# Sparse graph attention with residual norm: neighbour rows added up on TensorE, ELU and norm on ScalarE, the last twelve tiles in pairs

## What was changed

- The five gathered rows of each row are multiplied by their weights in place by one VectorE instruction per batch (`weights`), and TensorE adds them up with an identity as the stationary matrix, in the same PSUM sum as the compacted rows (`product`, now tile by tile between the chunks).
- VectorE takes only the reciprocal of the denominator (`inverse`). ScalarE computes the exponential and the positive part from PSUM with that scale (`elu`); VectorE joins them with the residual and takes the statistics with bn_stats and bn_aggr (`joined`); ScalarE applies the norm and stores (`normed`), but for the last two tiles, which VectorE norms and SyncE stores (`scaled`).
- Tiles 52 to 61 go as five pairs, 62 and 63 alone, and the steps of these seven batches are placed one by one. The gathers wait for the products of the group two before.
- Most tiles of the epilogue have two buffers, the last piece of the adjacency comes as two DMAs, and the gathers have six semaphores in place of four.

In the diff, long runs of removed lines are left out where the functions above show them.

```diff
@@ -51,16 +51,21 @@
-    batches = [list(range(TG * g, TG * g + TG)) for g in range(NG - 1)]
-    batches += [[NT - 4, NT - 3], [NT - 2], [NT - 1]]
+    FOURS = NG - 3
+    batches = [list(range(TG * g, TG * g + TG)) for g in range(FOURS)]
+    batches += [[t, t + 1] for t in range(TG * FOURS, NT - 2, 2)] + [[NT - 2], [NT - 1]]
     NB = len(batches)
     group = [b[0] // TG for b in batches]
     local = [slice(b[0] % TG, b[0] % TG + len(b)) for b in batches]
     size = [len(b) for b in batches]
     latest = [b[-1] for b in batches]
-    mine = [sum(size[k] for k in range(n % 4, n + 1, 4)) for n in range(NB)]
-    parts = [[t for t in (b[:2], b[2:]) if t] for b in batches]
-    part_at = [sum(len(p) for p in parts[:n]) for n in range(NB)]
+    SN = 6
+    mine = [sum(size[k] for k in range(n % SN, n + 1, SN)) for n in range(NB)]
+    def shares(n, k):
+        return local[k].start < local[n].stop and local[n].start < local[k].stop
+    before = [max((k for k in range(n) if shares(n, k)), default=-1) for n in range(NB)]
...
@@ -299,6 +306,15 @@
...
+        def sum_den(n):
+            ts, g2 = local[n], group[n] % 2
+            if size[n] == TG:
+                return (psum[:, 5:7, 0:2 * FV].rearrange("p b (t f) -> p b t f", f=FV)[:, :, :, F:FV],
+                        den[:, g2].rearrange("p (b t) o -> p b t o", b=2))
+            bank = psum[:, 0 if n == NB - 1 else 5 + ts.start // 2, 0:size[n] * FV]
+            return bank.rearrange("p (t f) -> p t f", f=FV)[:, :, F:FV], den[:, g2, ts, :]
...
@@ -313,11 +329,22 @@
                 slot = m % RA
                 if m >= RA:
                     sp.wait_ge(s_mask, DS * (m - RA + 1))
-                sp.dma_start(adj_ring[:, slot].rearrange("p q i -> p (q i)"), adj_t[m]).then_inc(s_adj[slot], 16)
+                if m < NT * DC - 1:
+                    sp.dma_start(adj_ring[:, slot].rearrange("p q i -> p (q i)"), adj_t[m]).then_inc(s_adj[slot], 16)
+                else:
+                    sp.dma_start(adj_ring[:, slot, 0:CJ].rearrange("p q i -> p (q i)"), adj_t[m][:, 0:CJ * P]
+                                 ).then_inc(s_adj[slot], 16)
+                    sp.dma_start(adj_ring[:, slot, CJ:DJ].rearrange("p q i -> p (q i)"), adj_t[m][:, CJ * P:DJ * P]
+                                 ).then_inc(s_adj_last, 16)
+            for n in range(NB - 2, NB):
+                sp.wait_ge(s_ylast, n - NB + 3)
+                sp.dma_start(out_rows[:, batches[n][0]:batches[n][-1] + 1, :], y_out[:, group[n] % 2, local[n], :]
+                             ).then_inc(s_out[group[n] % 2], 16)
...
@@ -374,19 +401,19 @@
                 k = group[n] % 2
                 pool.wait_ge(s_idx, 2 * n + 2)
                 if group[n] >= 2:
-                    pool.wait_ge(s_acc, group[n] - 1)
+                    pool.wait_ge(s_prod, sum(1 for g in group if g <= group[n] - 2))
...
@@ -399,26 +426,44 @@
         def _(act):
             def sign(n):
                 m = n // DS
-                act.wait_ge(s_adj[m % RA], m // RA * 16 + 16)
+                if n == NT * CH - 1:
+                    act.wait_ge(s_adj_last, 16)
+                else:
+                    act.wait_ge(s_adj[m % RA], m // RA * 16 + 16)
                 if n >= RM:
...
-            def exp_h(n):
-                act.wait_ge(s_neg, n + 1)
-                nc.scalar.activation(expd[:, local[n], :], neg[:, local[n], :], ACT.Exp).then_inc(s_exp, 1)
+            def elu(n):
+                g2 = group[n] % 2
+                act.wait_ge(s_inv, 2 * n + 2)
+                for t in range(local[n].start, local[n].stop):
+                    nc.scalar.activation(expd[:, g2, t, :], sum_at(n, t)[:, 0:F], ACT.Exp, scale=rden[:, g2, t, 0:1])
+                    op = nc.scalar.activation(agg[:, g2, t, :], sum_at(n, t)[:, 0:F], ACT.Relu,
+                                              scale=rden[:, g2, t, 0:1])
+                op.then_inc(s_elu, 1)
             def sqrt_var(n):
+                ts, g2 = local[n], group[n] % 2
                 act.wait_ge(s_var, n + 1)
-                nc.scalar.activation(sdev[:, local[n], :], vsum[:, local[n], :], ACT.Sqrt, bias=eps_sb[:, :]
+                nc.scalar.activation(sdev[:, g2, ts, :], moments[:, g2, ts, 1:2], ACT.Sqrt, bias=eps_sb[:, :]
                                      ).then_inc(s_sd, 1)
-            def store(n):
+            def normed(n):
+                g2 = group[n] % 2
+                act.wait_ge(s_shift, n + 1)
+                if out_stores(n):
+                    act.wait_ge(s_out[g2], 16 * out_stores(n))
+                for t in range(local[n].start, local[n].stop):
+                    op = nc.scalar.activation(y_out[:, g2, t, :], res[:, g2, t, :], ACT.Identity,
+                                              bias=shift[:, g2, t, 0:1], scale=rstd[:, g2, t, 0:1])
+                op.then_inc(s_y, 1)
                 act.wait_ge(s_y, n + 1)
-                act.dma_start(out_rows[:, batches[n][0]:batches[n][-1] + 1, :], y_out[:, group[n] % 2, local[n], :]
-                              ).then_inc(s_out[group[n] % 2], 16)
+                act.dma_start(out_rows[:, batches[n][0]:batches[n][-1] + 1, :], y_out[:, g2, local[n], :]
+                              ).then_inc(s_out[g2], 16)
...
             for it in range(NT):
-                for n in range(it * CH, it * CH + CH):
...
+                for c in range(CH):
+                    if it * CH + c >= 6:
+                        sign(it * CH + c)
+                    for b in range(FOURS):
+                        if (it, c) == (latest[b] + 8, 1):
+                            elu(b)
+                        if (it, c) == (latest[b] + 9, 3):
+                            sqrt_var(b)
+                        if (it, c) == (latest[b] + 10, 1):
+                            normed(b)
...
+            elu(NB - 4)
+            normed(NB - 5)
+            elu(NB - 3)
+            elu(NB - 2)
+            elu(NB - 1)
+            sqrt_var(NB - 4)
+            sqrt_var(NB - 3)
+            sqrt_var(NB - 2)
+            sqrt_var(NB - 1)
+            normed(NB - 4)
+            normed(NB - 3)
...
@@ -696,99 +751,78 @@
...
-            def spreads(n):
+            def weights(n):
                 T, ts, g2 = size[n], local[n], group[n] % 2
                 tiles = slice(batches[n][0], batches[n][-1] + 1)
-                dve.wait_ge(s_near[n % 4], 16 * ND * mine[n])
+                dve.wait_ge(s_near[n % SN], 16 * ND * mine[n])
                 nc.vector.tensor_tensor(wgt_all[:, ts, :], found[:, g2, ts, 0:ND, FV],
                                         gam[:, tiles].unsqueeze(2).to_broadcast([P, T, ND]),
                                         ALU.max).then_inc(s_wall, 1)
-                dve.wait_ge(s_far[n % 4], 16 * mine[n])
+                dve.wait_ge(s_wall, n + 1)
+                nc.vector.tensor_tensor(wgt[:, ts, :], wgt_all[:, ts, :], near[:, g2, ts, :],
+                                        ALU.mult).then_inc(s_w, 1)
+                dve.wait_ge(s_w, n + 1)
+                nc.vector.tensor_tensor(found[:, g2, ts, 0:ND, 0:FV], found[:, g2, ts, 0:ND, 0:FV],
+                                        wgt[:, ts, :].unsqueeze(3).to_broadcast([P, T, ND, FV]),
+                                        ALU.mult).then_inc(s_mac, 1)
+            def spreads(n):
+                ts, g2 = local[n], group[n] % 2
+                dve.wait_ge(s_far[n % SN], 16 * mine[n])
                 dve.wait_ge(s_oe, 3 * n + 3)
                 nc.vector.tensor_tensor(over_w[:, ts], over_gam[:, g2, ts], found[:, g2, ts, ND, FV],
                                         ALU.max).then_inc(s_ow, 1)
-                dve.wait_ge(s_wall, n + 1)
-                nc.vector.tensor_tensor(wgt[:, ts, :], wgt_all[:, ts, :], near[:, g2, ts, :],
-                                        ALU.mult).then_inc(s_w, 1)
                 dve.wait_ge(s_ow, n + 1)
                 for t in range(ts.start, ts.stop):
-                    op = nc.vector.tensor_scalar(spread[:, t, :], iota_row[:, :], over[:, g2, t, 2:3],
+                    op = nc.vector.tensor_scalar(spread[:, g2, t, :], iota_row[:, :], over[:, g2, t, 2:3],
                                                  over_w[:, t:t + 1], ALU.is_equal, ALU.mult)
...
+            def inverse(n):
+                ts, g2 = local[n], group[n] % 2
+                whole, kept = sum_den(n)
+                dve.wait_ge(s_prod, n + 1)
+                nc.vector.tensor_scalar(kept, whole, TINY, None, ALU.max).then_inc(s_inv, 1)
+                dve.wait_ge(s_inv, 2 * n + 1)
+                nc.vector.reciprocal(rden[:, g2, ts, :], den[:, g2, ts, :]).then_inc(s_inv, 1)
+            def joined(n):
+                ts, g2 = local[n], group[n] % 2
+                dve.wait_ge(s_elu, n + 1)
+                nc.vector.scalar_tensor_tensor(out=agg[:, g2, ts, :], in0=expd[:, g2, ts, :], scalar=1.0,
+                                               in1=agg[:, g2, ts, :], op0=ALU.min, op1=ALU.add).then_inc(s_stat, 1)
```

(219 more changed lines are left out.)

126 lines of the change are left out of this document (43 added, 83 removed).

## The program it belongs to

```python
x = 0.0002279 + 0.9999 * jax.random.normal(..., (8192, 128), jnp.float32)
adj = jax.random.bernoulli(..., 0.000488281, (8192, 8192)).astype(jnp.int32)

Wh = h @ W
Wh1 = Wh @ a[:OUT_F, :]
Wh2 = Wh @ a[OUT_F:, :]
e = jax.nn.leaky_relu(Wh1 + Wh2.T, 0.2)
attention = jnp.where(adj > 0, e, jnp.float32(-9e15))
attention = jax.nn.softmax(attention, axis=1)
gnn = jax.nn.elu(attention @ Wh)
out = _layernorm(x + gnn, axis=-1)
```

## Baseline

| | |
|---|---|
| time, median of 3 runs | 803.27 us (802.48 to 803.3) |
| profiled execution, its own time | 803.41 us |
| its span | 801.7 us |
| busy PE, DVE, ACT, POOL | 273.9, 499.8, 566.8, 390.5 us |
| mean granted TensorE clock | 0.525 of full speed |
| moved by DMA | 299.50 MB, mean 374 GB/s |
| instructions PE, DVE, ACT, POOL | 5722, 2060, 373, 403 |

### One profiled run, no edit

One profiled execution on the slowest core, in us unless ns is written; L12 is line 12 of the kernel. 1 busy time (PEld: TensorE's weight loads), 2 busy tenths in 40 slices (PEclk: granted clock), 3 DMA queues, 4 the chain that ended last, 5 costly groups with the idle time before them and its releaser, 6 DMA issues.

```text
span 801.7 us, 15370 instructions
## 1 busy us (share of the span) xinstructions
PE 273.9 (34%) x5722; PEld 220.0 (27%) x5722; DVE 499.8 (62%) x2060; ACT 566.8 (71%) x373; POOL 390.5 (49%) x403
## 2 busy tenths in 40 slices
PE   5932324242332424242332424242332424242210
PEld 5821213131221313131221313131222313131200
DVE  5584245566747476566757476565757476478886
ACT  2895767777878677776868687777868687777222
POOL 1010767265472727365472727365472727366640
PEclk9955555555555555555555555555555555555555
DMA  8999999999999999999999999999999999995110
GB/s 345 427 426 428 414 406 404 415 411 407 417 407 420 406 418 407 408 412 407 414 408 414 407 403 405 411 400 406 401 409 394 409 408 394 402 394 189 30 34 27
DMA packets 35580, 299.50 MB, mean 374 GB/s; under 512 B 9386, under 2 KB 10938, under 8 KB 18608
## 3 DMA queue, kind: packets, MB, share of 16 engines
q1 hardware_dynamic: 20016, 272.77, 83.0%
q0 software_dynamic: 12896, 21.54, 7.8%
q10 hardware_dynamic: 2592, 4.20, 1.4%
HBM read 298.32 MB, written 8.45 MB: 383 GB/s over the span
## 4 chain that ended last, share of the span: by engine, by line
DMA 70%; ACT 10%; issue 9%; DVE 7%; PE 3%; ACTq 0%; DVEq 0%
DMA adj_ring<-adj_t 70%; ACT mask_ring L405 9%; DVE acc L729 2%; PE psum L997 1%; ACT x_turn L428 1%; PE psum L1038 1%; PE psum L984 0%; DVE pack_tmp L496 0%; DVE stats L762 0%; DVE pack_sum L499 0%; PE psum L1012 0%; DVE agg L743 0%; DVE agg L747 0%; DVE res L758 0%; DVE y_out L789 0%
## 5 line engine op out<-in xcount | busy, mean ns | idle before, releaser
L405 ACT ACTIVATE mask_ring<-adj_ring,half 128x2048 bf16<-128x2048 int32 x256 | 498.1, 1993 | 174.5 <-DMA adj_ring<-adj_t 172.7
L380 POOL DMA_INDIRECT vals<-table,nbr_i x320 | 320.6, 1002 | 312.5 <-DVE nbr_i L611 188.8
L1012 PE MATMUL psum<-pack,mask_ring 128*128 128x8 bf16 x4096 | 149.5, 169 | 427.6 <-ACT mask_ring L405 427.6
L1012 PEld LDWEIGHTS psum<-pack,mask_ring 128*128 128x128 bf16 x4096 | 128.9, 105 | 475.6 <-ACT mask_ring L405 475.3
L557 DVE MAX8 word<-psum 128x8 f32<-128x512 f32 x64 | 44.8, 699 | 250.4 <-PE psum L1012 250.4
L729 DVE SCALAR_TENSOR_TENSOR acc<-vals,wgt,acc 128x129 f32<-128x129 f32 x256 | 79.5, 351 | 4.7
L386 POOL DMA_INDIRECT vals<-table,over_i x64 | 64.2, 1002 | 23.3 <-issue 19.2
L562 DVE MAX8 word<-left 128x8 f32<-128x512 f32 x64 | 44.5, 695 | 2.2
L559 DVE MATCH_REPLACE8 left<-word,psum 128x512 f32<-128x512 f32 x64 | 43.6, 681 | 0.0
L1038 PE MATMUL psum<-vals,spread 128*128 128x129 f32 x128 | 33.9, 442 | 16.5 <-DVE spread L716 16.5
L1007 PE MATMUL psum<-bias_rhs,one_row 1*128 1x512 bf16 x64 | 38.1, 595 | 0.0
(11 more groups left out here) (135 smaller groups left out, 429.7 us busy)
## 6 DMA issues: line engine op xcount, KB each, us to landing
adj_ring<-adj_t SPq DMA_DIRECT2D x128, 2048.0 KB
vals<-table,nbr_i POOLq DMA_INDIRECT x320
table<-vals POOLq DMA_DIRECT2D x4, 1040.0 KB, 20.3
x_all<-x SPq DMA_DIRECT2D x8, 512.0 KB, 6.8
out<-y_out ACTq DMA_DIRECT2D x15, 256.0 KB
vals<-table,over_i POOLq DMA_INDIRECT x64, 6.9
out<-y_out ACTq DMA_DIRECT2D x1, 128.0 KB
out<-y_out ACTq DMA_DIRECT2D x2, 64.0 KB
```

The costliest lines, as they stand in the source:

```text
L380: nc.gpsimd.indirect_dma_start(out=found[:, k, t, s, :], out_offset=None, in_=table, in_offset=bass.IndirectOffsetOnAxis(ap=nbr_i[:, k, t, ...
L405: nc.scalar.activation(mask_ring[:, n % RM].rearrange("p q i -> p (q i)"), adj_ring[:, m % RA, n % DS * CJ:(n % DS + 1) * CJ].rearrange("p ...
L1012: op = nc.tensor.matmul(psum[:, it % 4, at:at + WJ], mask_ring[:, n % RM, q, :], pack[:, :], start=False, stop=True, skip_group_check=True)
```

## Timing with the edit

Change in run time: -1.5%.

The changed kernel took 789.68 us (median of four runs, 789.2 to 794.04) against 802.88 us of the kernel before in the same runs: a ratio of 0.9848, 95% interval 0.9813 to 0.9884. That is 13.2 us faster, about half of the 25 us forecast, and 0.7 us above the predicted range.

A forecast was written before the change was run, and what follows sets the result against it. Bounds: adjacency stream to about 739 us, then VectorE's tail, relieved until TensorE limits. Four tiles' products (12.5) from near 755 end at 768; plus 5.5 and store 5, span 778.5, timed 780, some 5 less if the clock rises; 778, range 767 to 789.

The forecast's parts named there:

- The stream ends where it did: Up to about 739 us: the adjacency stream still sets the time, its end unmoved; the last mask comes at 741.
- ScalarE's extra work is hidden: Steady state: some 3 us more ELU and norm on ScalarE per four tiles fit in its idle time.
- The rival that had the ring of adjacency pieces starved in every four-tile period: Stream: longer ScalarE and TensorE blocks among masks cost 2 us per period, 32 in all against 24 won; slower had 0.03.
- VectorE is the tail's limit and gets relief: Tail, 739.15 to 801.7 us: VectorE nearly without pause; sums of about 1.6 us per tile become one product, at most 0.9.
- Pairs bring the last gather from 773 to about 755: Tail: pairs leave tiles 60 to 63 for the end and gathers skip waiting for sums; last gather 773 to about 755.
- TensorE takes over as the limit: Tail from near 755: six fp32 products per tile at 0.52 us, 12.5 us for four tiles, ending at 768.
- a case worth 5 us: TensorE's products: longer runs of them may lift the granted clock from 0.5, for some 5 us less.
- The first term: End of the stream: the last words and their decoding end near 749 us, after the last mask at 741.

## Looking back

### Why the prediction was half right

The main cause of the measured outcome, 13.2 us where 25 were forecast: from VectorE's start on the words of the last tile to the end the kernel became 22.6 us shorter in the traces, with 21.9 us of work left for VectorE there instead of 43.0, but these last words came 8.5 us later, because the pairs' work was placed among the last masks on ScalarE, whose queue runs in order, and among the packings on TensorE. With that work moved out of the way (on ScalarE the ELUs, roots and norms of tiles 52 to 57 behind the last mask, but for the ELU of 52 and 53; on TensorE the products of tiles 52 to 55 two or three chunks later; on VectorE the joins and scalings that need them behind the last words) the last words came at 741.3 us instead of 755.2 and the kernel took 779.4 us.

- **"The stream ends where it did" is the step that failed.** The forecast took the steady state, where ScalarE is busy 75 of 100 us, as the measure for the tail's beginning as well, and had the last mask end at 741 us; it ended at 754.5. The data were there by about 736. Two waits held the masks and their packing: ScalarE's norms of tiles 52 to 55 waited 6.69 and 2.07 us for factors from VectorE (moving them alone gave 4.4 us), and TensorE's product of tile 52 waited 8.1 us for a PSUM bank with the packing behind it (moving the products of tiles 52 to 55 alone gave 1.9 us, which is not clear of the noise, and both moves together 6.6). The rest was the engines' own work for the pairs: moving ScalarE's remaining ELUs, roots and table loads together with VectorE's joins and scalings gave another 3.7 us (779.4 against 783.05). The two engines were not moved apart; by the traces the last words came 6.4 us earlier, 2.6 by ScalarE's masks and 3.8 by VectorE, which held them back once the waits were gone, and 3.1 of the 6.4 came back behind them. With all of it moved the last mask ended at 739.4 us, so the step holds where nothing stands in front of the masks.
- **ScalarE's extra work is hidden: true up to tile 58.** ScalarE went from 75.21 to 83.72 us in the 100 us from 500 on, with the DMA engines full, and tile 58 began 1.7 us earlier than before. The rival that had the ring of adjacency pieces starved in every four-tile period, for 811 us, did not come; its mechanism, blocks standing in order among the masks, did, in the last five tiles only, where each pair brings its own table loads and its factors are made behind words that wait for these masks. The Trainium skill, page "PSUM — Partial Sum Buffer", section "Engine vs sequencer instructions", says that the queues of ScalarE, VectorE and GpSimd are strictly first in, first out; the 6.69 us wait with six masks queued behind it agrees.
- **VectorE is the tail's limit and gets relief: right.** VectorE's one product over a tile's five weighted rows (645 columns) took 0.83 to 0.89 us (at most 0.9 was forecast). That of four tiles (2580 columns) took 2.85 us; before, their sums took some 6.3 (2.58 for eight of the ten instructions of each half). From the last words on, VectorE's work fell from 43.0 us to 27.3 with the new arithmetic and the old batches, and to 21.9 with the pairs.
- **Pairs bring the last gather from 773 to about 755: not as placed.** It was issued at 768.25, since it stands in a row behind late words; with the work moved out of the way it was issued at 759.2. With the old batches and the new arithmetic the kernel took 789.18 us, no more than the full change: its last words were 12.4 us earlier and its rest 13.6 us longer. So, as placed, the pairs were worth nothing net; with the masks unblocked they and the placing were worth some 10 us.
- **TensorE takes over as the limit: in part, and its term was over-sized.** The last four tiles' products were to take 12.5 us at 0.52 us per fp32 product. Three took 5.8 us in a row (765.83 to 771.65) and the last 1.6, 7.4 in all: from the start of one tile to the next, the first took 2.7 us, the second 1.6 and the third 1.5. It was not the limit throughout: it waited 2.55 us before the first and 1.57 us before the last for VectorE's weighted rows. The granted clock was 0.81 from 760 to 780 us; the forecast had named this as a case worth 5 us and left it out of the sum.
- **The sum again, by spans:** the forecast was 778.5, measured 787.6, 9.1 more. The last words and their decoding ended near 761.6 instead of 749 (+12.6); from there to the first product took 4.2 instead of 6 (-1.8); the products up to the last one's end, 9.0 instead of 13 (-4.0); from there to the end 12.8 instead of 10.5 (+2.3). The first term carries the miss; the others together took 3.5 us off it. That the kernel with the work moved came within 2 us of the forecast (779.4 against 778) is partly luck: its span has the products 3.7 us shorter than forecast and the two stretches around them 3.7 us longer.

What stays open: the parts of the arithmetic (the product in place, the sums on TensorE, the ELU on ScalarE, the split last piece) were not separated. The run with the old batches holds them all. Nor was ScalarE's share of the last 3.7 us separated from VectorE's.

### What to carry to other kernels

When work moves to an engine whose average load leaves room, read the order of its queue in the last stage as well: an instruction that waits for a result made from data still behind it in the same queue stops the whole pipeline, however idle the engine is on average. Here the same arithmetic in another order was worth 10.3 us, four fifths of what the change itself won. After each such move, look again which engine came last: here, with both waits gone, it was VectorE, which began the last words 4.4 us after they were ready. A finer batch at the end shortens the drain (here from 46.1 us behind the last words to 32.4) but repeats each batch's fixed costs and waits among the last pieces of the input, so its leftover work belongs behind the last piece.

### What the runs showed of the hardware

- TensorE's granted clock rose with the fp32 products among the packing: 0.616 over the span against 0.525, and 0.60 against 0.50 in the steady stretch, a mean between the two levels of 0.5 and 1.0 (1.2 and 2.4 GHz). In a run of products after 2.55 us of idle time, this timeline of TensorE after the change shows the first ten instructions (five products) at 2.52 us and the third ten at 1.28; the granted clock was 0.50 from 765.83 to 768.30, 0.83 from 768.50 to 770.10 and 1.00 from 770.10 to 771.65:

```profile
765.83 2.52 PE L1115 MATMUL psum<-vals,ident 128*128 128x129 f32 x10 [2.55 <-DVE vals L766]
768.14 0.64 PE L1118 MATMUL psum<-vals,spread 128*128 128x129 f32 x2
768.57 1.51 PE L1115 MATMUL psum<-vals,ident 128*128 128x129 f32 x10
769.92 0.39 PE L1118 MATMUL psum<-vals,spread 128*128 128x129 f32 x2
770.14 1.28 PE L1115 MATMUL psum<-vals,ident 128*128 128x129 f32 x10
```

- A switch of ScalarE's functions cost 1.28 us and little more: after the change a mask ended at 690.26 us, the load began at 690.27, and the exponential at 691.56:

```profile
686.36 3.90 ACT L435 ACTIVATE mask_ring<-adj_ring,half 128x2048 bf16<-128x2048 int32 x2 [1.23 <-DMA adj_ring<-adj_t]
690.27 1.28 ACT L444 ACT_TABLE_LOAD   x1
691.56 0.37 ACT L444 ACTIVATE expd<-psum,rden 128x128 f32<-128x128 f32 x1
```

The Trainium skill, page "ScalarE: Activation LUTs", section "What ACT_TABLE_LOAD costs", gives about 1283 ns for the load, which the trace agrees with, and another 1380 ns or so for a drain with every switch, which these rows do not show; here the measurement decides.
